# A four-layer graph network on eight cores: first weights split by pieces, eight warming products fewer, waits and engine orders written anew

## The chip, the cores and the metric

The kernel runs on the 8 cores of one Trainium2 chip, and each core works on its own 16 graphs without talking to the others. The metric is the device time in microseconds (us) of one execution, which is that of the slowest core. Each core has TensorE (PE, matrix products into PSUM banks), VectorE (DVE), ScalarE (ACT), GpSimd (POOL) and SyncE (SP), which here only issues DMA transfers. Each engine runs its own instruction list in order, and the engines meet through semaphores.

## The reference, cut to what is computed

128 graphs of 128 nodes with 256 features pass four layers; each layer adds its result to x. All graphs share one adjacency matrix. A layer normalises x, takes the positive part, and then works as follows.

```python
h = maximum(layernorm(x), 0)
# layer 0: an MLP, a GAT over all nodes, a second MLP, a GAT masked by adj
out = relu(h @ mlp1_w + mlp1_b);  res = out            # 256 -> 512
out = elu(gat(out, None, W_fc, a_fc)) + res            # 512 -> 512
out = relu(out @ mlp2_w + mlp2_b);  res = out          # 512 -> 256
x = x + relu(elu(gat(out, adj, W_hand, a_hand)) + res)
# gat: H = inp @ W; e = leaky_relu(H @ a_src + (H @ a_dst).T); elu(softmax(e) @ H)
# layer 1: four heads of the same attention, masked by adj, then elu
# layer 2: four heads of softmax(q k^T / 8) v with weights q, k, v and o
# layer 3: softmax(leaky_relu((h W1)(h W2)^T)) (h W3), masked, then relu
```

## The kernel before

A core handles its graphs as 8 **units** of two (`G = 2`), so that a unit is a tile of 128 partitions (nodes) by 2 x 256. Weights and activations are float32; each float32 product is made as three faster products of a rounded high half and a low half (`three`: high by high, high by low, low by high). So every activation that goes into a product is written twice: ACT copies the high half out of PSUM or SBUF, and DVE subtracts it from the original to get the low half. Weights are split in the same way once, at the start (`weight_hi` on ACT, `weight_lo` on DVE).

Nothing is scheduled by a program: each engine's work is a list of calls written out by hand at the end of its block (`warm(0, 0); warm(0, 1); xt(0); m1(0, 0); xt(1); ...` on PE), and a call names a step and a unit. Steps of different units are woven into each other, so that PE works on one unit while ACT, DVE and POOL prepare another. The names that come up below, for unit u:

- Layer 0: `a_stats`, `a_rstd` (POOL), `a_normalise` make the normalised x; PE transposes it (`xt`); `xt_hi` and `xt_lo` write its halves; `m1(u, 0)` and `m1(u, 1)` are the first MLP, two blocks of 12 products; `h1(u, g)` is the first GAT's product per graph, 12 products of 512 columns; `dots`, `diag` and `s1` make its scores, `less_max`, `exp`, `inverse` and `norm` (POOL) its softmax, `p` its transposes, `v1` its values; then `m2`, `h2`, `s2`, `v2`, `y0` for the second MLP and GAT.
- Layer 1: `bx`, `f_l1`, `nodes`, `s_l1`, a softmax that ends with POOL's `b_norm`, its transposes `bp`, and `v_l1`. Layer 2: `bx(u, 2)`, `qk`, `nodes`, `s_l2`, `bp(u, 2, g)`, `v_l2`, `y_l2`. Layer 3: `x_c`, `g_c`, `h_c`, `s_c`, `p_c` and `y_c`; the last writes out x.
- `fold(0, 0)` and `fold(0, 1)` multiply two weights into one, once; DVE's `folded` splits them.
- `warm` is 20 float32 products of a 128 x 128 identity into bank 7 that nobody reads, at PE's start. A float32 product of two float32 operands is two passes in the trace, so 20 of them are x40.

**Room.** PSUM has 8 banks, and a table (`BANK_JOBS`) lists for each bank which step uses it after which; `claim` makes PE wait until the step before has been read out. SBUF is cut into 54 pages, and `PAGE_TILES` lists the tiles that follow each other in each; `room` makes the writer wait until the tile before is no longer needed. In nearly all steps the wait for room is written ahead of the wait for the step's data. Of an instruction's waits, the compiled program puts the one that is written last ahead of it as an instruction of its own, and the one written first is carried by the instruction itself.

**Weights.** `w_plan` names ten weights, in 256 KB pieces: two of w_mlp1, four of w_fc, two of w_mlp2, one of each other. SP issues the loads in the order x0, w_mlp1, vectors, x1, w_fc, a_fc, x2, w_mlp2, and so on. `weight_hi(0, i)` waits until all pieces of weight i have landed and copies all of them; `weight_lo` does all of them on DVE and raises `w_split` by one per weight; `need_split(u, name)` is what PE waits for. The weights k, v, o and h3 share one landing semaphore.

The lines that the steps below touch: `three` L408 to L410, transposes L419, `warm` L478, `s1` L503, `v1` L518, `v_l1` L598, `s_c` L666 and L670, `y_c` L683 (all PE); `weight_hi` L721, `xt_hi` L728, `m1` L737, `m1_hi` L743, layer 3's `x_c` L882, `lrelu_c` L897 (ACT); `weight_lo` L967, `stats` L1023 to L1027, `normalise` L1032 for all layers, `xt_lo` L1048, `dots` L1073, `x_c_lo` L1215, `less_max_c` L1220 (DVE); `rstd` L1298 and L1300, `norm` L1313, `b_norm` L1323, `norm_c` L1353 (POOL).

## Time and profile before

| | |
|---|---|
| median of 3 runs | 371.57 us (370.22 to 385.78) |
| the profiled execution's own time | 372.02 us |
| its span, core 4, the slowest | 370.2 us |
| the other cores' spans | 366.6 to 369.1 us |
| PE busy | 335.1 us, 90% |
| DVE busy | 289.2 us, 78% |
| ACT busy | 265.5 us, 72% |
| POOL busy | 113.9 us, 31% |
| mean granted clock of PE, core 4 | 0.972 of full speed |

The profile is of one execution on core 4; times count from the span's start. PE is TensorE's products, PEld its weight loads, which overlap them. A row of a timeline or of a list of groups gives the program line, the operation and its tiles (buffer numbers left out), what the time of the row was, and in brackets how long the engine had been idle before it and what ended that wait. PEclk is the clock that TensorE was granted, 1.00 being its full speed.

### The profile page before, as it was taken

The page shows a single profiled execution, that of the slowest core. Times are in us where ns is not written, and L with a number is a line of the kernel's source. Part 1 is how long each engine was busy: PE and PEld are TensorE (multiplying, and loading weights), DVE is VectorE, ACT ScalarE, POOL GpSimd, SP SyncE. Part 2 cuts the span into 40 slices and gives each one's busy share as a digit, 9 for nine tenths or more (in the row PEclk, how much of TensorE's full clock was granted, in tenths as well). Part 3 has the DMA queues.
Part 4 walks back from the last instruction along what each step waited for, and adds up shares of the span by engine and source line. Part 5 has one row for each costly group of instructions (what it writes and reads, how often), then busy time and mean ns, then how long its engine had stood idle before and what let it go on. Part 6 is the DMA issues. An engine that isn't in the chain of part 4 may idle for free. (4 is left out here: it accounts for less than half of the span.)

```text
span 370.2 us, 7652 instructions; the slowest of 8 cores (366.6 to 370.2 us)
## 1 busy us (share of the span) xinstructions
PE 335.1 (90%) x2536; PEld 305.5 (83%) x2536; DVE 289.2 (78%) x779; ACT 265.5 (72%) x776; POOL 113.9 (31%) x154
## 2 busy tenths in 40 slices
...
GB/s 160 314 266 121 3 0 2 1 2 1 2 2 2 1 2 2 1 1 2 2 1 0 3 2 2 1 3 0 2 2 2 2 2 8 79 59 28 6 25 28
DMA packets 5510, 10.53 MB, mean 28 GB/s; under 512 B 736, under 2 KB 864, under 8 KB 5472
## 3 DMA queue, kind: packets, MB, share of 16 engines
...
## 5 line engine op out<-in xcount | busy, mean ns | idle before, releaser
L419 PE MATMUL bank<-ident,page 128*128 128x128 f32 x336 | 47.0, 276 | 16.1 <-DVE page L1032 8.2
L419 PEld LDWEIGHTS bank<-ident,page 128*128 128x128 f32 x336 | 37.4, 141 | 21.9 <-issue 20.4
L1323 POOL TENSOR_TENSOR page<-page,stat 128x512 f32<-128x512 f32 x32 | 33.8, 1059 | 41.6 <-DVE stat L1173 25.9
L408 PE MATMUL bank<-page_f32r,mlp_w_hi 128*128 128x256 f32 x128 | 39.0, 305 | 5.9 <-DVE page_f32r L1048 5.3
L409 PE MATMUL bank<-page_f32r,mlp_w_hi 128*128 128x256 f32 x128 | 37.2, 291 | 0.0
L410 PE MATMUL bank<-page_f32r,mlp_w_lo 128*128 128x256 f32 x128 | 37.2, 291 | 0.0
L1032 DVE TENSOR_SCALAR page<-x,stat 128x256 f32<-128x256 f32 x64 | 32.3, 547 | 6.2 <-POOL stat L1300 5.9
L1298 POOL TENSOR_TENSOR stat<-stat,eps_t 128x2 f32<-128x2 f32 x32 | 9.3, 289 | 85.1 <-DVE stat L1027 85.1
L1313 POOL TENSOR_TENSOR page<-page,stat 128x256 f32<-128x256 f32 x16 | 10.0, 628 | 78.6 <-DVE stat L1089 78.6
L408 PEld LDWEIGHTS bank<-page_f32r,mlp_w_hi 128*128 128x128 f32 x128 | 25.5, 199 | 7.3 <-DVE page_f32r L1048 5.8
L1073 DVE SCALAR_TENSOR_TENSOR page<-page,fc_a 128x512 f32<-128x512 f32 x32 | 23.6, 772 | 4.5 <-ACT page L748 3.5
L408 PE MATMUL bank<-fc_w_hi,page_f32r 128*128 128x512 f32 x64 | 26.3, 412 | 0.0
L843 ACT ACTIVATE page<-page,stat 128x128 f32<-128x128 f32 x64 | 24.9, 402 | 1.8 <-DVE stat L1160 1.8
L409 PEld LDWEIGHTS bank<-page_f32r,mlp_w_hi 128*128 128x128 f32 x128 | 25.6, 200 | 0.1
L410 PEld LDWEIGHTS bank<-page_f32r,mlp_w_lo 128*128 128x128 f32 x128 | 25.6, 200 | 0.0
L409 PE MATMUL bank<-fc_w_lo,page_f32r 128*128 128x512 f32 x64 | 25.2, 394 | 0.0
L410 PE MATMUL bank<-fc_w_hi,page_f32r 128*128 128x512 f32 x64 | 25.1, 392 | 0.0
L1300 POOL TENSOR_TENSOR stat<-stat,pow_t 128x2 f32<-128x2 f32 x32 | 24.2, 757 | 2.5
L843 ACT ACTIVATE page<-bank,stat 128x128 f32<-128x128 f32 x64 | 22.6, 382 | 3.0 <-DVE stat L1164 2.9
L1023 DVE BATCH_NORM_STATS2 stat<-x 128x6 f32<-128x256 f32 x64 | 23.7, 411 | 0.7 <-DMA x<-in_x 0.6
L782 ACT ACTIVATE page<-page 128x512 f32<-128x512 f32 x24 | 15.2, 634 | 6.3 <-DVE page L1095 6.3
L851 ACT ACTIVATE page<-bank 128x512 f32<-128x512 f32 x32 | 18.2, 606 | 1.9 <-PE bank L419 1.7
...
## 6 DMA issues: line engine op xcount, KB each, us to landing
x<-in_x SPq DMA_DIRECT2D x8, 256.0 KB, 10.9
out<-x SPq DMA_DIRECT2D x8, 256.0 KB, 2.1
page<-in_w_mlp SPq DMA_DIRECT2D x4, 256.0 KB, 6.9
page<-in_w_fc SPq DMA_DIRECT2D x4, 256.0 KB, 8.0
...
page<-in_w_hand SPq DMA_DIRECT2D x1, 256.0 KB, 9.5
page<-in_w_l1T SPq DMA_DIRECT2D x1, 256.0 KB, 11.3
```

Of the source, the lines that this page charges most:

```text
L408: nc.tensor.matmul(psum, lhs[0], rhs[0], start=start, stop=False)
L409: nc.tensor.matmul(psum, lhs[0], rhs[1], start=False, stop=False)
L410: return nc.tensor.matmul(psum, lhs[1], rhs[0], start=False, stop=stop)
L419: last = nc.tensor.transpose(psum[:, i * P:(i + 1) * P], s, ident[:, :])
L782: nc.scalar.activation(tile("e", u, k), tile("e", u, k), ACT.Exp).then_inc(elu_step("e2", u, k)[0], 1)
L843: last = nc.scalar.activation(z[:, h * N:(h + 1) * N], src[:, h * N:(h + 1) * N], ACT.Exp, bias=row_max(u)[:, g * HEADS + h:g * HEADS + h ...
L851: nc.scalar.activation(tile(f"bpt{l}", u, g), bank(f"{l}p", u, g)[:, :], ACT.Copy).then_inc(J[f"{l}p"].taken, 1)
L1023: last = nc.vector.bn_stats(st[:, g, :], src[:, g, :])
L1032: last = nc.vector.tensor_scalar(xn[:, g, :], src[:, g, :], mv[:, g, 0:1], rs[:, g:g + 1], ALU.subtract, ALU.mult)
L1073: last = nc.vector.scalar_tensor_tensor(out=unused[:, 0:a.shape[2]], in0=h, scalar=1.0, in1=a[:, k, :], op0=ALU.mult, op1=ALU.mult, accum_ ...
L1300: return nc.gpsimd.tensor_tensor(rs, ve, pow_t[:, :], ALU.pow)
L1323: nc.gpsimd.tensor_tensor(z, z, spread(row_inv(u)[:, g * HEADS:(g + 1) * HEADS]), ALU.mult).then_inc(S[f"b{l}_norm"], 1)
```

## The change

Four things are changed; the arithmetic stays.

**Pieces.** The plan of the weights becomes a list of 15 pieces (`w_parts`). The two pieces of w_mlp1 and the four of w_fc each have a landing semaphore and are split one by one, with one call of `weight_hi` and `weight_lo` per piece. PE waits for a piece when it first uses it, inside `project` and `project_long`. The three pieces of w_mlp2 and w_hand share a semaphore, w_l1 has one, and the five of q, k, v, o and h3 share one. The DMA issues keep their order.

```diff
-        w_plan = [("w_mlp1", mlp1_w, 2), ("w_fc", fc_w, 4), ("w_mlp2", mlp2_w, 2), ("w_hand", hand_w, 1), ("w_l1", l1_w, 1), ("w_q", q_w, 1),
...
-        late_loaded = sem("w_k_v_o_h3_loaded")
...
+        w_parts = [(name, w, slice(c, c + n)) for name, w, n in w_plan for c in range(0, w[0].shape[1], n)]
+        w_loaded = [(sem(f"w_part{i}_loaded"), 16) for i in range(HC + FC)]
+        w_loaded += [(sem("w_mlp2_hand_loaded"), 16 * 3)] * 3 + [(sem("w_l1_loaded"), 16)] + [(sem("w_late_loaded"), 16 * 5)] * 5
+        SPLIT = {(name, c): i + 1 for i, (name, _, cs) in enumerate(w_parts) for c in range(cs.start, cs.stop)}
...
                         for c in range(chunks):
+                            if part and i == 0:
+                                need_split(*part, c)
                             last = three(psum[:, i * T:(i + 1) * T], both(w, ALL, c, slice(m * P, (m + 1) * P)),
...
                 def weight_hi(u, i):
...
-                    act.wait_ge(loaded, count)
-                    for s, part in enumerate(st):
-                        last = nc.scalar.activation(w[0][:, s * per:(s + 1) * per, :], cols(part, per), ACT.Copy)
-                    last.then_inc(w_hi_ready, 1)
+                    _, w, cs = w_parts[i]
+                    act.wait_ge(*w_loaded[i])
+                    nc.scalar.activation(w[0][:, cs, :], cols(tile("w", i), cs.stop - cs.start), ACT.Copy).then_inc(w_hi_ready, 1)
```

**Warming.** 12 products instead of 20.

```diff
-                    for _ in range((12, 8)[k]):
+                    for _ in range((8, 4)[k]):
```

**Waits.** In nearly every step of PE, ACT, DVE and POOL the wait for the data is now written first and the wait for room behind it (`p` keeps its order, and a step with one wait has nothing to change). One step of PE and one of ACT as examples of some sixty:

```diff
                 def bp(u, l, g):
+                    pe.wait_ge(S[f"b{l}_norm"], at(u, G, g))
                     psum = claim(f"{l}p", u, g)
-                    pe.wait_ge(S[f"b{l}_norm"], at(u, G, g))
...
                 def x_c(u):
+                    act.wait_ge(*full("3x", u))
                     room(act, "cin", u, 0)
-                    act.wait_ge(*full("3x", u))
```

**Orders.** The four engines' lists of calls, `BANK_JOBS` and `PAGE_TILES` are written anew. The lists hold the same steps. PE's list at its start and its end:

```diff
-                warm(0, 0); warm(0, 1); xt(0); m1(0, 0); xt(1); m1(0, 1); m1(1, 0); m1(1, 1); h1(0, 0); h1(0, 1); xt(2); xt(3); fold(0, 0)
...
+                warm(0, 0); warm(0, 1); xt(0); m1(0, 0); m1(0, 1); xt(1); m1(1, 0); m1(1, 1); h1(0, 0); h1(0, 1); xt(2); fold(0, 0); xt(3)
+                s1(0); h1(1, 0); h1(1, 1); p(0, 0); m1(2, 0); v1(0, 0); v1(0, 1); m1(2, 1); m1(3, 0); m1(3, 1); s1(1); m2(0, 0); m2(0, 1)
...
-                y_l2(6); v_l1(7); p_c(3); p_c(4); h_c(5); g_c(5); y_c(3); y_c(4); bx(7, 2); x_c(6); s_c(5); qk(7, "2k"); qk(7, "2q"); g_c(6)
-                s_l2(7); p_c(5); nodes(7, 2); y_c(5); h_c(6); s_c(6); bp(7, 2, 0); bp(7, 2, 1); v_l2(7); p_c(6); y_l2(7); y_c(6); x_c(7)
-                g_c(7); h_c(7); s_c(7); p_c(7); y_c(7)
+                y_c(1); y_c(2); y_l2(5); nodes(6, 2); bp(6, 2, 0); bp(6, 2, 1); bp(7, 1, 0); bp(7, 1, 1); v_l2(6); v_l1(7); y_l2(6); s_c(3)
+                s_c(4); h_c(3); h_c(4); x_c(5); x_c(6); bx(7, 2); p_c(3); p_c(4); y_c(3); qk(7, "2k"); qk(7, "2q"); g_c(5); s_l2(7); g_c(6)
+                s_c(5); nodes(7, 2); bp(7, 2, 0); s_c(6); bp(7, 2, 1); y_c(4); v_l2(7); p_c(5); h_c(5); y_l2(7); h_c(6); y_c(5); p_c(6)
+                y_c(6); x_c(7); g_c(7); h_c(7); s_c(7); p_c(7); y_c(7)
```

In the rows of the compiled programs below, ACT starts with the two pieces of w_mlp1 (page1 and page2), then copies unit 0's transposed x (bank0); page3 to page6 are the pieces of w_fc, the rows with `vectors` evict `m1`, and `page26` is m1's high half. ACT's start before:

```order
L721 ACTIVATE mlp1_w_hi<-page1 128x512
L721 ACTIVATE mlp1_w_hi<-page2 128x512
L728 ACTIVATE page13_f32r_62<-bank0 128x512
L721 ACTIVATE fc_w_hi<-page3 128x512
L721 ACTIVATE fc_w_hi<-page4 128x512
L721 ACTIVATE fc_w_hi<-page5 128x512
L721 ACTIVATE fc_w_hi<-page6 128x512
L728 ACTIVATE page23_f32r_72<-bank2 128x512
L737 ACTIVATE page24<-bank1,vectors 128x256 x2
L737 ACTIVATE page25<-bank3,vectors 128x256 x2
L743 ACTIVATE page26_f32r_75<-page24 128x512
```

The same place of the changed kernel, where `bank3` is unit 1's transposed x and bank1 and bank2 are m1(0, 0) and m1(0, 1):

```order
L719 ACTIVATE mlp1_w_hi<-page1 128x512
L719 ACTIVATE mlp1_w_hi<-page2 128x512
L724 ACTIVATE page13_f32r_62<-bank0 128x512
L719 ACTIVATE fc_w_hi<-page3 128x512
L733 ACTIVATE page22<-bank1,vectors 128x256 x2
L719 ACTIVATE fc_w_hi<-page4 128x512
L733 ACTIVATE page24<-bank2,vectors 128x256 x2
L724 ACTIVATE page25_f32r_74<-bank3 128x512
L719 ACTIVATE fc_w_hi<-page5 128x512
L719 ACTIVATE fc_w_hi<-page6 128x512
L739 ACTIVATE page27_f32r_76<-page22 128x512
L739 ACTIVATE page28_f32r_77<-page24 128x512
```

The pieces of w_fc no longer stand together; m1's evictions and unit 1's high half have moved in among them.

DVE at its start before, from the row behind unit 0's normalising (`page10`): `stat1` is the statistics of unit 1, `page22` its normalised x, and the rows with `bank0` and `bank2` among their inputs are the low halves (`xt_lo`) of units 0 and 1:

```order
L967 TENSOR_TENSOR mlp1_w_lo<-page1,mlp1_w_hi 128x512
L967 TENSOR_TENSOR mlp1_w_lo<-page2,mlp1_w_hi 128x512
L1023 BN_STATS stat1<-x1 128x6 x2
L1025 MEMSET carrier 128x1
L1027 BN_AGGR stat1<-stat1 128x2 x2
L1048 SCALAR_TENSOR_TENSOR page19_f32r_68<-bank0,page13_f32r_62 128x512
L1032 TENSOR_SCALAR page22<-x1,stat1 128x256 x2
L967 TENSOR_TENSOR fc_w_lo<-page3,fc_w_hi 128x512
L967 TENSOR_TENSOR fc_w_lo<-page4,fc_w_hi 128x512
L967 TENSOR_TENSOR fc_w_lo<-page5,fc_w_hi 128x512
L967 TENSOR_TENSOR fc_w_lo<-page6,fc_w_hi 128x512
L1048 SCALAR_TENSOR_TENSOR page27_f32r_76<-bank2,page23_f32r_72 128x512
```

And in the changed kernel, where the second normalised x is page23 and unit 1's low half reads bank3:

```order
L960 TENSOR_TENSOR mlp1_w_lo<-page1,mlp1_w_hi 128x512
L1024 TENSOR_SCALAR page10<-x0,stat0 128x256 x2
L960 TENSOR_TENSOR mlp1_w_lo<-page2,mlp1_w_hi 128x512
L1040 SCALAR_TENSOR_TENSOR page15_f32r_64<-bank0,page13_f32r_62 128x512
L1015 BN_STATS stat1<-x1 128x6 x2
L1017 MEMSET carrier 128x1
L1019 BN_AGGR stat1<-stat1 128x2 x2
L960 TENSOR_TENSOR fc_w_lo<-page3,fc_w_hi 128x512
L1024 TENSOR_SCALAR page23<-x1,stat1 128x256 x2
L960 TENSOR_TENSOR fc_w_lo<-page4,fc_w_hi 128x512
L1040 SCALAR_TENSOR_TENSOR page26_f32r_75<-bank3,page25_f32r_74 128x512
L960 TENSOR_TENSOR fc_w_lo<-page5,fc_w_hi 128x512
```

The first piece of w_mlp1 has moved ahead of unit 0's normalising; unit 1's statistics have moved behind unit 0's low half; two of w_fc's four low halves now stand behind unit 1's low half instead of ahead of it.

PE near its end before, from `y_l2(7)`, whose last three products stand first, over `y_c(6)` (L683) and the transposes `x_c(7)` (L419) to the first products of `g_c(7)`:

```order
L408 MATMUL bank<-o_w_hi,page_f32r 128x256
L409 MATMUL bank<-o_w_lo,page_f32r 128x256
L410 MATMUL bank<-o_w_hi,page_f32r 128x256
L683 MATMUL bank<-page 128x256 x2
L419 MATMUL bank<-ident,page 128x128 x4
L408 MATMUL bank<-page_f32r,bil_w_hi 128x256
L409 MATMUL bank<-page_f32r,bil_w_hi 128x256
L410 MATMUL bank<-page_f32r,bil_w_lo 128x256
```

In the changed kernel the same stretch begins with the last three products of `h_c(6)`, and L418 and L684 are the lines of the transposes and of `y_c`:

```order
L407 MATMUL bank<-h_w_hi,page_f32r 128x256
L408 MATMUL bank<-h_w_lo,page_f32r 128x256
L409 MATMUL bank<-h_w_hi,page_f32r 128x256
L684 MATMUL bank<-page 128x256 x2
L418 MATMUL bank<-ident,page 128x128 x2
L684 MATMUL bank<-page 128x256 x2
L418 MATMUL bank<-ident,page 128x128 x4
L407 MATMUL bank<-page_f32r,bil_w_hi 128x256
L408 MATMUL bank<-page_f32r,bil_w_hi 128x256
L409 MATMUL bank<-page_f32r,bil_w_lo 128x256
```

Between y_l2(7) and x_c(7) there are now h_c(6), y_c(5) and p_c(6), which stood earlier, beside y_c(6).

## Rows read from the trace of the kernel before

**Rows 1.** The span by stages, core 4: us, busy us of each engine, PEclk, DMA share, GB/s.

```profile
0.00:45.00 45.00, 37.30 (x212) 34.18 (x213) 32.98 (x104) 23.74 (x49) 6.55 (x21) 0.92 0.62 177
...
100.00:300.00 200.00, 190.29 (x1547) 175.34 (x1546) 173.96 (x455) 161.99 (x497) 77.55 (x94) 1.00 0.01 1
300.00:322.85 22.85, 22.85 (x193) 20.96 (x192) 13.96 (x39) 17.54 (x61) 6.44 (x9) 1.00 0.10 36
...
340.00:370.30 30.30, 16.83 (x104) 13.87 (x102) 7.21 (x19) 8.02 (x24) 5.47 (x7) 0.76 0.07 27
sum 370.30, PE 335.06 PEld 305.46 DVE 289.22 ACT 265.50 POOL 113.91; mean PE 55.84 PEld 50.91 DVE 48.20 ACT 44.25 POOL 18.99
```

**Rows 2.** Timeline of the start, core 4: start us, us, engine, line, operation [idle before, releaser].

```profile
1.17 0.89 SPq L355 DMA_DIRECT2D page<-in_w_mlp  x2
...
1.85 7.56 PE L478 MATMUL bank<-ident 128*128 128x128 f32 x40 [1.85 <-POOL pow_t L1292]
...
5.95 0.74 DVE L1032 TENSOR_SCALAR page<-x,stat 128x256 f32<-128x256 f32 x2 [1.10 <-POOL stat L1300]
...
11.27 0.39 PE L408 MATMUL bank<-page_f32r,mlp_w_hi 128*128 128x256 f32 x1 [1.42 <-DVE page_f32r L1048]
...
13.37 2.19 ACT L721 ACTIVATE fc_w_hi<-page 128x512 fp32r<-128x512 f32 x4 [2.88 <-DMA page<-in_w_fc]
...
18.01 0.68 DVE L1048 SCALAR_TENSOR_TENSOR page_f32r<-bank,page_f32r 128x512 fp32r<-128x512 f32 x1
...
18.75 0.58 PE L408 MATMUL bank<-page_f32r,mlp_w_hi 128*128 128x256 f32 x1 [3.91 <-DVE page_f32r L1048]
...
31.57 0.64 ACT L721 ACTIVATE k_w_hi<-page 128x512 fp32r<-128x512 f32 x1
...
40.28 2.02 PE L518 MATMUL bank<-page 128*128 128x128 f32 x16 [0.52 <-issue]
```

**Rows 3.** The table by stages again, in pieces of five microseconds.

```profile
0.00:5.00 5.00, 3.15 (x14) 3.15 (x15) 2.72 (x19) 1.28 (x1) 1.09 (x11) 1.00 0.60 164
...
20.00:25.00 5.00, 5.00 (x23) 4.81 (x23) 4.33 (x16) 2.28 (x6) 2.25 (x4) 0.51 0.87 270
...
355.00:360.00 5.00, 5.00 (x27) 4.96 (x27) 0.00 (x0) 0.79 (x2) 0.68 (x1) 0.56 0.01 3
```

**Rows 4.** Timeline of the end, core 4: PE's, ACT's and DVE's own rows.

```profile
320.94 1.90 PE L598 MATMUL bank<-page 128*128 128x64 f32 x16
...
339.30 0.47 PE L408 MATMUL bank<-h_w_hi,page_f32r 128*128 128x256 f32 x1
...
340.92 0.28 PE L666 MATMUL bank<-mask_gt,ident_bf 128*128 128x256 bf16 x1
...
352.11 0.67 PE L419 MATMUL bank<-ident,page 128*128 128x128 f32 x4 [2.91 <-DVE page L1032]
...
352.87 0.60 ACT L882 ACTIVATE page_f32r<-bank 128x512 fp32r<-128x512 f32 x1 [6.45 <-PE bank L419]
...
360.83 0.38 ACT L897 ACTIVATE page<-bank 128x256 f32<-128x256 f32 x1 [0.42 <-PE bank L670]
...
361.24 0.42 DVE L1220 TENSOR_REDUCE stat<-page 128x2 f32<-128x256 f32 x1 [6.98 <-ACT page L897]
```

**Rows 5.** DMA issues between 1.1 and 1.5; the last number is us to landing.

```profile
page<-in_w_mlp SPq DMA_DIRECT2D x1, 256.0 KB, 3.5
```

**Rows 6.** The table by stages, core 5, around a clock loss.

```profile
8.50:12.00 3.50, 0.78 (x7) 0.61 (x6) 2.93 (x9) 0.60 (x1) 0.89 (x2) 1.00 0.92 236
12.00:15.50 3.50, 3.50 (x20) 3.50 (x19) 0.57 (x2) 1.32 (x3) 0.00 (x0) 0.52 1.05 398
```

**Rows 7.** PE's waits: for which line, us in total, times, longest us.

```profile
PE bank L419 <- DVE page L1032: 8.2, 9, 2.9
...
PE bank L419 <- POOL page L1323: 2.5, 3, 1.2
...
PE bank L503 <- DVE page L1080: 0.2, 1, 0.2
```

More of the change, by code:

```diff
@@ L702, in _ @@
-                bx(5, 1); bx(4, 2); bp(3, 2, 1); v1(7, 1); s_c(0); f_l1(5); v_l2(3); m2(7, 0); nodes(5, 1); s2(6); s_l1(5, 0); s_l1(5, 1)
-                qk(4, "2q"); y_l2(3); p(6, 1); qk(4, "2k"); nodes(4, 2); v2(6); bp(5, 1, 0); x_c(3); bp(5, 1, 1); p_c(0); s_l2(4); v_l1(5)
-                g_c(3); y0(6); s_c(1); bp(4, 2, 0); m2(7, 1); s_c(2); h_c(0); bx(6, 1); bp(4, 2, 1); p_c(1); bx(5, 2); h2(7); f_l1(6)
-                nodes(6, 1); qk(5, "2q"); v_l2(4); s2(7); s_l1(6, 0); s_l1(6, 1); qk(5, "2k"); y_l2(4); p_c(2); p(7, 1); nodes(5, 2); v2(7)
```

442 lines of the change are left out of this document (218 added, 224 removed), and 153 rows, old and new, of tables (BANK_JOBS, PAGE_TILES).

## The prediction

> **What bounds the kernel now.** I read a table by stages first. TensorE (PE) works 335.1 of the 370.3 us, VectorE (DVE) 289.2, and PE is short of work mostly at the two ends: it idles 7.7 us of the first 45, 9.7 of the 200 from 100 on, none from 300 to 322.85, and 13.5 of the last 30.3, where the granted clock is 0.76 besides [rows 1]. So the time is PE's work, a slow start, a slow end, and some ten microseconds of short stalls between.
>
> Then I followed the start in the timeline. Warming products hold PE from 1.85 to 9.41, though unit 0's normalised x is there at 6.69 [rows 2]. PE then waits 1.42 us for the low half of unit 0's x, and 3.91 us, until 18.75, for that of unit 1 [rows 2]. The second wait is an order on ACT and DVE, not a missing landing: the four high halves of w_fc hold ACT from 13.37 to 15.56, and the low halves go over DVE in one step before unit 1's low half comes at 18.01 [rows 2]. The wait is paid twice: behind it the granted clock is 0.51 [rows 3], so PE does unit 1's m1 at 1.2 GHz instead of 2.4. At the end PE waits 2.91 us for unit 7's normalised x [rows 4], and in the five microseconds from 355 its clock is 0.56 [rows 3].
>
> **The change part by part.** The sum is made against the profiled execution, 372.0 us: a span of 370.2 and 1.8 around it. The median of the runs is 371.6, so the base is 0.4 above it.
>
> *The start.* Four edits act together; the DMA issues keep their order, so landings stay. (a) Eight warming products are 16 of the 40 passes. The first 14 passes fill 3.15 us, 0.225 each [rows 3]; 24 passes then end near 7.25. (b) On DVE the low half of w_mlp1's first piece now stands ahead of a_normalise(0). That piece lands at 1.17 + 3.5 = 4.7 [rows 2, 5]; 0.55 on ACT (a quarter of the 2.19 for four [rows 2]) and 0.68 on DVE (as its row at 18.01) give 5.9, while a_normalise could start at 5.95 anyway: nothing lost, and warming covers 0.5 us more. If the piece landed 2 us later, the transposes and all behind them would come 1.3 us later. (c) Transposes 7.3 to 7.95, high half to 8.6, low half to 9.3: m1(0,0) starts near 9.4, before it was 11.27. (d) m1(0,1) follows with no transposes between: 24 products at 0.13 (twelve take 1.6 [rows 4]) end near 12.4. The transposes of unit 1 end at 13.0; ACT first evicts m1(0,1) (0.8), then come high half and low half (0.65 each): m1(1,0) near 14.6 instead of 18.75. w_fc's pieces are split in gaps of ACT and DVE: the last is landed by 13.37, when ACT was let go [rows 2], and split by 16. So h1(0,0) starts at 17.6, when m1(1,1) ends, and unit 0's 24 products of h1 end at 22.8 (512 columns at full clock as 256 at half: 23 in 5.0 us [rows 3]).
>
> Part is given back at once. s1(0) now stands ahead of h1(1,0), and its diagonal needs ACT's copy of h1(0,1) (0.6), DVE's dots (1.2), folded(0,0) (1.0) and the diagonal (0.4), with DVE busy behind two loads: about 26.9, while PE has work only to 24.6. PE stalls 2.3 us in a place that h1(1,0) covered. From 26.9: s1, h1(1,*) 5.2, p(0,0), m1(2,0) 1.5, so v1(0,0) starts near 34.5 instead of 40.28 [rows 2], with 1.5 us more done (m1(2,0)) and 1.9 less (the second fold, moved later). Net gain 5.3 us; DVE has done as much as before at that point, so the gain is carried on.
>
> New waits: w_mlp2's high half waits for w_hand as well; behind it on ACT stands h1(0,0)'s eviction, due near 20, whose dots have the 2.6 us of h1(0,1) in hand: 0. The q, k, v, o and h3 pieces wait for the last of the five. Four of them had one signal before, and ACT came through it at 31.57 without idling [rows 2]; now it comes near 31, with pt(0,0) and h1(1,1)'s eviction behind. At most 0.5 us, which m1(2,0) covers: 0; beyond that each microsecond is one on v1(0,0).
>
> The clock is the doubt. PE will idle about 1.4, 1.6 and 2.3 us. Idling 1.42 us kept the clock on core 4; on core 5, 2.72 of 3.5 us idle lost it, and the 3.5 us behind were granted 0.52 [rows 6]: half of them, 1.7, is lost. The slowest of eight cores counts, so I take one such loss: **start -3.6**, bounds -5.3 (none) and -1.9 (two).
>
> *The end.* v_l1(7), unit 7's last step of layer 1, ends on PE at 322.8 [rows 4]; 47.4 us follow. The new order puts y_l2(6), s_c(3), s_c(4), h_c(3), h_c(4) and x_c(5) behind it, which stood ahead. With twelve products as 1.6 us [rows 4], s_c as 1.0 and x_c as 0.5 these are 7.0 us of PE work (rounded down, 0.3 of it in overlaps). What follows does not grow by that, since it has idle time. bx(7,2) comes after 7.0 us of work, before after 5.8 (+1.2). p_c(3), p_c(4), y_c(3) before qk(7): +0.3; bp(7,2,0) with less work ahead: +0.3; p_c(5) and h_c(5) before y_l2(7): +0.3. The 3.9 us from y_l2(7)'s end to x_c(7), 2.9 of them idle [rows 4], take h_c(6), y_c(5), p_c(6) and y_c(6): +0. With PE busy there, the 24 products of g_c(7) and h_c(7) run at full clock, 0.13 instead of 0.22: -2.2. Shorter handovers in this chain: -0.8. Sum -0.9. If v_l1(7) comes the whole 7.0 us earlier the end brings -7.9; if chains over other engines hold it where it is, -0.9. PE was busy through all of 300 to 322.85 [rows 1], which speaks for the first; the 9.7 us idle in the middle show that such chains do end PE's waits. I take three quarters: **end -6.0**.
>
> *Waits written the other way round.* Of two waits, the one written first is carried by the instruction and the other stands by itself ahead of it. A step with its data wait alone starts 0.03 us behind its data (less_max_c at 361.24, ACT's row before it ends at 361.21 [rows 4]), m1(1,0), whose bank is free, 0.06 (18.75 behind 18.69 [rows 2]). Where room was written first it was 0.09 (x_c's copy at 352.87 behind 352.78 [rows 4]). So about 0.07 comes off a handover that ends a wait. PE's list of waits has 18 lines with 33 waits (the first, one of the middle and the last are in [rows 7]); four gain nothing (warming, p, two of m1). 29 x 0.07: **handovers -2.0**, bounds 0 (no gain if the bank comes last) and -5 (one or two more on ACT and DVE behind each).
>
> *Order in the middle.* No PE work is added. Counted in PE's work between a step and the one that needs it, links are as before within some 2 us either way; the layer-1 softmax, s_l1 to bp, has 5.3 to 9.8 us, before 6.4 to 11.6. I put it at **0**, bounds -4 and +5.
>
> Sum: 372.0 - 3.6 - 6.0 - 2.0 = **360.4 us**, 3.0% under the median.
>
> **The rivals.**
> *The clock is lost (B).* If the slowest core loses it behind all three gaps, 1.7 us each instead of once, the start brings -0.2 and the time is 363.8. For it: core 5's lost clock. Against: each gap here is shorter than 2.72. The Trainium skill ("TensorE: Matmul & The Clock Gate", Loop structure matters more than you think) calls long waits between matmuls the pattern that goes cold, to half clock; by that rule a change that takes warming products out and leaves gaps goes wrong here. The trace agrees for the gap of 3.91 us, not for that of 1.42.
>
> *The end moves nothing (C).* Chains over ACT, DVE and POOL set v_l1(7), not PE's work. Then the end gives -0.9: 365.5. For it: DVE and POOL end most of PE's waits [rows 7]. Against: PE's full 22.85 us.
>
> *Slower (D).* The layer-1 softmax gets 1 to 2 us less PE work to hide behind in most units. If its true latency is about 9 us, PE stalls some 1.6 us in each of 8 units: 12.8, more than the 11.6 won, 373.2 us. It decides from 1.45 us a unit. For it: three waits on POOL's normalising already, up to 1.2 us [rows 7]. Against: its steps unloaded add to about 5 us.
>
> **How the numbers follow.** Forecast 0.68, B 0.10, C 0.16, D 0.06. The forecast's own range is 355 to 364. To hold eight in ten the range takes in B and most of C, and at the lower end the bounds of end and handovers together: 353.5 to 367. What a measurement of this kernel can tell from no change is about 2%, that is below 364.1 or above 379.0: faster 0.75 (the forecast and most of B), same 0.23, slower 0.02 (D with a stall twice as long).
>
> **What would show it.** Warming ends near 7.3; m1(1,0) starts near 14.6 and v1(0,0) near 34.5; a stall of 2 us before s1(0); v_l1(7) ends between 311 and 314 and some 46.5 us follow; g_c(7) at 0.13 us a product; under 9 us of idle PE in the last 30; x_c's copy 0.03 behind its data. Wrong, if the clock is at half over five microseconds before 30, v_l1(7) ends later than 317, or PE's waits on POOL's layer-1 normalising come to 6 us.

## The result and the profile after

The changed kernel takes 358.25 us (median of 4 runs, 356.81 to 358.68) against 371.61 (370.22 to 385.78): a ratio of 0.9648, 95% interval 0.9622 to 0.9674, 3.5% faster. Runs more than 1.5% above the fastest of their kernel, as the one of 385.78, are slow ones and left out of the ratios. The forecast was 360.4, with a range of 353.5 to 367.0. Run again beside its own variants it took 356.29 (354.59 to 358.49), ratio 0.9589 (0.9529 to 0.9649); why it spreads by 4 us is told below. The profiled execution took 358.04, with core 3 the slowest at 356.3.

The page's first lines, against PE's 335.1 and DVE's 289.2 us before [rows 1]:

```profile
span 356.3 us, 7616 instructions; the slowest of 8 cores (351.1 to 356.3 us)
...
PE 331.6 (93%) x2520; PEld 300.3 (84%) x2520; DVE 285.7 (80%) x779; ACT 262.6 (74%) x776; POOL 116.2 (33%) x154
```

The span is 14.0 us shorter. PE works 3.4 us less (335.06 to 331.6), nearly all of it the eight warming products (7.56 to 4.30 us); the other 10.6 us are waits that are gone. To see where, the table by stages is cut at two points of PE's program that both kernels have: the start of v1(0,0) and the end of v_l1(7). The kernel before, core 4 (stretch, us, then busy time of PE, PEld, DVE, ACT and POOL, PEclk, DMA share, GB/s):

```profile
0.00:40.28 40.28, 32.58 (x172) 29.46 (x173) 28.29 (x95) 20.87 (x43) 6.55 (x21) 0.92 0.69 198
40.28:322.85 282.57, 269.22 (x2135) 247.33 (x2136) 243.56 (x643) 227.08 (x680) 95.09 (x118) 1.00 0.01 4
322.85:370.30 47.45, 33.25 (x231) 28.68 (x229) 17.37 (x43) 17.55 (x53) 12.27 (x15) 0.85 0.08 28
```

The changed kernel, core 3, the same cuts, and below them two stretches of five microseconds of its start:

```profile
0.00:39.93 39.93, 31.12 (x160) 27.16 (x161) 28.72 (x97) 21.18 (x43) 6.44 (x21) 0.87 0.69 200
39.93:309.84 269.91, 262.84 (x2074) 240.00 (x2073) 237.22 (x632) 220.27 (x667) 96.81 (x116) 1.00 0.01 4
309.84:356.30 46.46, 37.66 (x290) 33.20 (x288) 19.73 (x52) 21.16 (x66) 12.92 (x17) 0.93 0.08 29
...
15.00:20.00 5.00, 4.12 (x19) 4.12 (x20) 4.00 (x10) 3.29 (x8) 0.66 (x2) 0.50 1.03 309
...
30.00:35.00 5.00, 4.53 (x13) 3.44 (x14) 5.00 (x13) 1.50 (x6) 0.61 (x1) 0.70 0.14 50
```

| stage | length before | after | difference | PE busy | PE idle |
|---|---|---|---|---|---|
| up to v1(0,0) | 40.28 | 39.93 | -0.35 | 32.58 to 31.12 | 7.70 to 8.81 |
| to the end of v_l1(7) | 282.57 | 269.91 | -12.66 | 269.22 to 262.84 | 13.35 to 7.07 |
| to the end | 47.45 | 46.46 | -0.99 | 33.25 to 37.66 | 14.20 to 8.80 |

On the slowest core the start gives almost nothing. That is this execution's slowest core: over the eight cores v1(0,0) starts between 35.75 and 39.93, in the kernel before between 38.71 and 40.53, and in a second profiled execution of the changed kernel (354.59 us) between 35.09 and 37.69. The middle gives nearly all: 6.4 us of it is PE work, most of it moved behind v_l1(7), and 6.3 us is waiting that has gone. This is so on every core: PE idles 13.3 to 13.4 us in the middle before, 7.0 to 7.7 after. The end took that work in and still got shorter.

The timeline of the changed kernel, core 3, with PE's rows at the start, one row each of ACT and DVE there, and the end:

```profile
1.85 4.30 PE L481 MATMUL bank<-ident 128*128 128x128 f32 x24 [1.85 <-POOL pow_t L1285]
...
8.66 0.39 PE L407 MATMUL bank<-page_f32r,mlp_w_hi 128*128 128x256 f32 x1 [1.41 <-DVE page_f32r L1040]
...
11.76 0.63 ACT L719 ACTIVATE fc_w_hi<-page 128x512 fp32r<-128x512 f32 x1 [3.87 <-DMA page<-in_w_fc]
...
12.42 0.69 DVE L960 TENSOR_TENSOR fc_w_lo<-page,fc_w_hi 128x512 fp32r<-128x512 f32 x1 [2.86 <-ACT fc_w_hi L719]
...
13.81 0.66 PE L418 MATMUL bank<-ident,page 128*128 128x128 f32 x4 [2.03 <-DVE page L1024]
15.88 0.58 PE L407 MATMUL bank<-page_f32r,mlp_w_hi 128*128 128x256 f32 x1 [1.41 <-DVE page_f32r L1040]
...
30.47 0.70 PE L504 MATMUL bank<-page,ones 128*128 128x256 f32 x2 [1.66 <-DVE page L1072]
...
39.93 1.95 PE L519 MATMUL bank<-page 128*128 128x128 f32 x16
...
307.84 2.00 PE L599 MATMUL bank<-page 128*128 128x64 f32 x16
...
319.53 0.47 PE L407 MATMUL bank<-page_f32r,k_w_hi 128*128 128x256 f32 x1
...
340.93 0.60 PE L418 MATMUL bank<-ident,page 128*128 128x128 f32 x4
...
341.56 0.60 ACT L878 ACTIVATE page_f32r<-bank 128x512 fp32r<-128x512 f32 x1 [1.66 <-PE bank L418]
...
342.94 0.39 PE L407 MATMUL bank<-page_f32r,bil_w_hi 128*128 128x256 f32 x1 [1.41 <-DVE page_f32r L1207]
...
345.91 0.28 PE L667 MATMUL bank<-mask_gt,ident_bf 128*128 128x256 bf16 x1
...
349.82 0.69 PE L418 MATMUL bank<-ident,page 128*128 128x128 f32 x2 [2.73 <-POOL page L1346]
350.98 2.07 PE L684 MATMUL bank<-page 128*128 128x256 f32 x4 [0.47 <-ACT page L904]
```

At the start, warming now ends at 6.15, and m1(0,0) begins at 8.66, 2.6 us sooner than the 11.27 of [rows 2]. Unit 1 is no longer held by ACT's four pieces in a row. But DVE has the first low half of w_fc ahead of unit 1's normalising, ACT gets that piece only at 11.76, and DVE stands idle 2.86 us for it; so the transposes of unit 1 come at 13.81 and m1(1,0) at 15.88. PE has idled 1.41, 2.03 and 1.41 us, and the granted clock falls: 0.50 from 15 to 20, which is 1.2 GHz throughout, and, behind a wait of 1.66 us, 0.70 from 30 to 35. v1(0,0) starts at 39.93. At the end the transposes x_c(7) follow y_c(6) without a wait (2.91 before [rows 4]), ACT's copy begins 0.03 us behind them (340.93 + 0.60, 341.56), and g_c(7) and h_c(7) take 2.97 us for 24 products, 0.124 each. What is left are 1.41 us for unit 7's low half and 2.73 for its normalised softmax.

Two lines of PE's waits that answer to [rows 7] (for which line, us in total, times, longest us):

```profile
PE bank L418 <- DVE page L1024: 4.6, 6, 2.0
...
PE bank L418 <- POOL page L1316: 1.0, 2, 0.8
```

PE's waits for DVE's normalising (L1024, before L1032) fell from 8.2 to 4.6 us, those for POOL's layer-1 normalising from 2.5 to 1.0. The spans of two of the cores, with their mean granted clock:

```profile
core 3: 356.3 us, clock 0.976
...
core 6: 351.1 us, clock 0.990
```

The eight cores do the same work; core 6, with the higher clock, started v1(0,0) at 35.75 and was done 5.2 us before core 3, 4.2 of them won by then.

### The profile page after: what moved, and what is told of

Its sections match the earlier page's. It is cut to its first block and busy times, and to the rows that moved or that the text cites. A ratio compares the mean times of both kernels' runs of the same rounds, so it can differ in the third digit from the quotient of the medians.

```text
span 356.3 us, 7616 instructions; the slowest of 8 cores (351.1 to 356.3 us)
## 1 busy us (share of the span) xinstructions
PE 331.6 (93%) x2520; PEld 300.3 (84%) x2520; DVE 285.7 (80%) x779; ACT 262.6 (74%) x776; POOL 116.2 (33%) x154
## 5 line engine op out<-in xcount | busy, mean ns | idle before, releaser
L418 PE MATMUL bank<-ident,page 128*128 128x128 f32 x336 | 47.5, 277 | 8.7 <-DVE page L1024 4.6
L1316 POOL TENSOR_TENSOR page<-page,stat 128x512 f32<-128x512 f32 x32 | 35.8, 1121 | 53.1 <-DVE stat L1161 30.1
L418 PEld LDWEIGHTS bank<-ident,page 128*128 128x128 f32 x336 | 37.5, 141 | 14.0 <-DVE page L1024 7.0
L407 PE MATMUL bank<-page_f32r,mlp_w_hi 128*128 128x256 f32 x128 | 39.9, 312 | 3.0 <-DVE page_f32r L1040 2.8
L408 PE MATMUL bank<-page_f32r,mlp_w_hi 128*128 128x256 f32 x128 | 37.2, 290 | 0.0
L409 PE MATMUL bank<-page_f32r,mlp_w_lo 128*128 128x256 f32 x128 | 37.2, 290 | 0.0
L1291 POOL TENSOR_TENSOR stat<-stat,eps_t 128x2 f32<-128x2 f32 x32 | 8.3, 259 | 88.4 <-DVE stat L1019 88.4
L1306 POOL TENSOR_TENSOR page<-page,stat 128x256 f32<-128x256 f32 x16 | 10.8, 672 | 61.5 <-DVE stat L1081 61.4
L1024 DVE TENSOR_SCALAR page<-x,stat 128x256 f32<-128x256 f32 x64 | 28.2, 482 | 1.9 <-POOL stat L1293 1.6
L407 PE MATMUL bank<-fc_w_hi,page_f32r 128*128 128x512 f32 x64 | 26.9, 420 | 0.0
L409 PE MATMUL bank<-fc_w_hi,page_f32r 128*128 128x512 f32 x64 | 25.7, 401 | 0.0
L1065 DVE SCALAR_TENSOR_TENSOR page<-page,fc_a 128x512 f32<-128x512 f32 x32 | 22.4, 736 | 1.3 <-ACT page L744 1.2
L847 ACT ACTIVATE page<-bank 128x512 f32<-128x512 f32 x32 | 17.8, 605 | 3.8 <-PE bank L418 3.7
L744 ACT ACTIVATE page<-bank 128x512 f32<-128x512 f32 x16 | 9.4, 599 | 12.1 <-PE bank L409 12.0
## 6 DMA issues: line engine op xcount, KB each, us to landing
rows<-in_rows SPq DMA_DIRECT2D x1, 512.0 KB, 11.4
```

The source lines that it names most:

```text
L407: nc.tensor.matmul(psum, lhs[0], rhs[0], start=start, stop=False)
L408: nc.tensor.matmul(psum, lhs[0], rhs[1], start=False, stop=False)
L409: return nc.tensor.matmul(psum, lhs[1], rhs[0], start=False, stop=stop)
L418: last = nc.tensor.transpose(psum[:, i * P:(i + 1) * P], s, ident[:, :])
L847: nc.scalar.activation(tile(f"bpt{l}", u, g), bank(f"{l}p", u, g)[:, :], ACT.Copy).then_inc(J[f"{l}p"].taken, 1)
L1024: last = nc.vector.tensor_scalar(xn[:, g, :], src[:, g, :], mv[:, g, 0:1], rs[:, g:g + 1], ALU.subtract, ALU.mult)
```

## The experiments

Twelve kernels were run, each beside the kernel before, and the changed kernel was once more among them:

> The changed kernel once more, so that its variants have it beside them: 357 to 359 us.

Measured: 356.29 us, a little under what was expected. Its runs and those of the first comparison lie from 354.59 to 358.68, so a variant of it is told apart only where it leaves that span.

### The order of the waits, alone and undone

Data waits first, in the kernel before, in every step that has both waits:

```diff
                 def bp(u, l, g):
+                    pe.wait_ge(S[f"b{l}_norm"], at(u, G, g))
                     psum = claim(f"{l}p", u, g)
-                    pe.wait_ge(S[f"b{l}_norm"], at(u, G, g))
```

> The kernel before with one edit: in every step the data wait is written ahead of the wait for room, orders and tables untouched. Theory H (handovers): each handover that ends a wait gets 0.06 to 0.07 us shorter, on PE and on the engines that feed it; the waits between v1(0,0) and the end of v_l1(7), 13.3 us idle on PE before, fall by 3 to 6 us and the time by 3 to 6 us, to about 366 to 368. My prediction's own term for it was -2.0. Rival O (order): the new order took the 6.2 us of idle out of the middle, and this edit alone gives under 1 us, 370.5 to 372.

Measured: 368.63 us, ratio 0.9918 (0.9898 to 0.9938), 2.8 us less, just short of theory H's 3 to 6. The stretch from v1(0,0) to the end of v_l1(7), core 2:

```profile
40.52:322.52 282.00, 270.72 (x2135) 249.00 (x2136) 243.87 (x644) 227.09 (x680) 95.86 (x118) 0.99 0.01 4
```

PE's idle time in it is 282.00 - 270.72 = 11.3 us, before 13.35; on the other seven cores it is 11.5. The reverse, the same edit backwards in the changed kernel:

> The changed kernel with one edit: the wait for room is written ahead of the data wait again in every step. Theory H (handovers): 3 to 6 us more, and PE's idle time between v1(0,0) and the end of v_l1(7) goes from 7.1 us to 10 or more. My prediction's term was 2.0. Rival O (order): under 1 us more, idle 7 to 8.

Measured: 360.57 us, ratio 0.9697 (0.9644 to 0.9751), 4.3 us above the changed kernel beside it and 2.3 above its first median. The same stretch, core 5:

```profile
40.52:312.44 271.92, 263.56 (x2074) 240.15 (x2073) 237.46 (x632) 220.41 (x667) 96.29 (x116) 1.00 0.01 4
```

Idle time is 8.4 us, in the changed kernel 7.1; on the other cores it is 8.3 to 8.4 against 7.0 to 7.1, with one at 7.7. So both theories have a part: the order of the waits takes 1.3 to 2.1 us out of the middle, the new order of the steps 4.2 (11.3 to 7.1) to 5.0 (13.35 to 8.4).

### The pieces, alone and in their places

The kernel before with w_fc and w_mlp1 landed and split by pieces, the calls left where the whole weights stood; w_mlp2 and w_hand come to share a landing signal here, as in the changed kernel. ACT's line:

```diff
-                weight_hi(0, 0); xt_hi(0); weight_hi(0, 1); xt_hi(1); m1(0, 0); m1(0, 1); m1_hi(0, 0); weight_hi(0, 2); weight_hi(0, 3)
+                weight_hi(0, 0); weight_hi(0, 1); xt_hi(0); weight_hi(0, 2); weight_hi(0, 3); weight_hi(0, 4); weight_hi(0, 5); xt_hi(1); m1(0, 0); m1(0, 1); m1_hi(0, 0); weight_hi(0, 6); weight_hi(0, 7); weight_hi(0, 8)
```

> The kernel before with one edit: w_mlp1 and w_fc get a landing semaphore per piece and are split piece by piece, at the places where the whole weights stood; order, warming and waits as before. Theory P (pieces alone suffice): ACT no longer waits for the last piece of w_fc at 13.37 before it touches the first, unit 1's low half is there near 15.4 instead of 18.7, PE's wait of 3.91 us shrinks to about 0.6 and the clock stays up: 3 to 5 us less, about 367 to 368.5. Rival Q (the order decides): the four pieces still stand ahead of unit 1's halves on ACT and DVE, and the last lands near 13.4 anyway: 0 to 1.5 us less, 370 to 371.6.

Measured: 373.53 us, ratio 1.0056 (1.0031 to 1.0080): 2.1 us slower, which neither theory had. Timeline, core 4, PE, ACT and DVE:

```profile
15.46 0.38 PE L408 MATMUL bank<-page_f32r,mlp_w_hi 128*128 128x256 f32 x1 [0.69 <-DVE page_f32r L1042]
...
20.32 0.17 DVE L1008 TENSOR_SCALAR vectors<-vectors 128x2 f32<-128x2 f32 x1 [4.91 <-DMA page<-in_adj]
...
21.31 1.15 ACT L720 ACTIVATE mlp_w_hi<-page 128x512 fp32r<-128x512 f32 x2 [5.14 <-DMA page<-in_w_hand]
...
24.28 0.79 PE L408 MATMUL bank<-fc_w_hi,page_f32r 128*128 128x512 f32 x1 [5.69 <-DVE page_f32r L1048]
```

Unit 1's wait is down to 0.69 us and m1(1,0) at 15.46, as theory P said. Then ACT comes to w_mlp2's high half at 16.17 (21.31 - 5.14), finds that w_hand, which shares its landing signal, has not landed, and stands 5.14 us with m1's second high half and unit 1's evictions behind it; DVE stands 4.91 us for adj. h1(0,0) waits 5.69 us for the low half that comes out of the two, and 2.6 to 4.7 us on the other seven cores. The shared signal is not the whole of it: w_hand's own copy stands ahead of m1's second high half on ACT's list in any case, and DVE's wait is for adj alone. What was won ahead of m1(1,0) is lost again two steps later. If the place of these two steps is the cause, moving them to where the changed kernel has them should bring the gain out. One of the lines, DVE's:

```diff
-xt_lo(1); input_consts(0); m1_lo(0, 0); m1_lo(0, 1); a_stats(2); a_stats(3); m1_lo(1, 0); a_normalise(2)
+xt_lo(1); m1_lo(0, 0); m1_lo(0, 1); a_stats(2); a_stats(3); m1_lo(1, 0); input_consts(0); a_normalise(2)
```

> The pieces alone took unit 1's wait from 3.91 to 0.69 us on the core read, but made a new one of 5.69 ahead of h1(0,0), behind the shared landing of w_mlp2 and w_hand on ACT and of adj on DVE. Here the same kernel with those steps moved out of the way, to the places that they have in the changed kernel: the high halves of w_mlp2 and w_hand behind m1's last high half, those of q, k, v, o, h3 behind the first softmax's exponentials, input_consts behind m1_lo(1,0); PE's order stays that of before. Theory P2 (pieces and places together make the start): h1(0,0) starts near 19, v1(0,0) near 36 to 37, 3 to 4 us earlier than before: 367.5 to 368.5. Rival Q2 (the start is not carried on): PE runs into the next chain, and the time is within 1 us of before.

Measured: 369.70 us, ratio 0.9944 (0.9921 to 0.9968), some 2 us less than before. Two of PE's rows on core 1, the slowest:

```profile
24.39 0.63 PE L419 MATMUL bank<-ident,page 128*128 128x128 f32 x4 [1.46 <-DVE page L1027]
...
38.17 2.02 PE L520 MATMUL bank<-page 128*128 128x128 f32 x16 [1.55 <-ACT page L746]
```

Against the run with the steps in their old place this is 3.8 us less, so their place was the cause of the loss. On the slowest core two shorter waits are left ahead of v1(0,0), which starts at 38.17 instead of 40.28. P2's mechanism is there, at half its price: the seven other cores start v1(0,0) between 35.4 and 37.2, and the slowest one counts.

With the data waits first and 12 warming products as well:

> The kernel before with everything but the new orders of the middle and the end: pieces with their steps moved as in the run beside this one, data waits first, 12 warming products. If the parts add, start (-3 to -4) and handovers (-2.8, as measured alone) give 364.5 to 366; what is left to the changed kernel's 356.3 to 358.3, some 8 us, is then the new order of the middle and the end. Rival: the shorter start makes the handovers worth more or less, outside 363.5 to 367.

Measured: 366.47 us, ratio 0.9873 (0.9843 to 0.9903), 4.7 us less by the ratio, half a microsecond above what was expected and inside the rival's bounds. By the ratios, 2.1 for the pieces in their places (0.9944) and 3.0 for the waits (0.9918) add to 5.1, so the parts add within their uncertainty, and the warming products bring nothing that shows. From 366.5 to the changed kernel's 356.3 to 358.3 there are 8 to 10 us, which only the new order of the steps, with its tables of banks and pages, is left to explain. The trace shows where they lie: from v1(0,0) to the end of v_l1(7) PE idles 11.4 to 11.6 us on this kernel's eight cores and 7.0 to 7.7 on the changed kernel's, while v1(0,0) starts between 35.01 and 37.66, no later than with the new order.

The pieces' own landing, undone in the changed kernel:

```diff
-        w_loaded = [(sem(f"w_part{i}_loaded"), 16) for i in range(HC + FC)]
+        w_loaded = [(sem("w_mlp1_loaded"), 16 * FC)] * FC + [(sem("w_fc_loaded"), 16 * HC)] * HC
```

> The changed kernel with one edit: all pieces of w_mlp1 share a landing semaphore again, and so do the four of w_fc; they are still split one by one, at the same places. ACT then stops at the first piece of w_fc until the fourth has landed, near 13.4, and m1(0,0)'s eviction stands behind it. Theory P (the landing of a piece matters): m1(1,0) comes 2 to 3 us later, near 17.5, with a longer wait and a lower clock: 2 to 4 us more than the changed kernel, 359 to 361. Rival Q: order alone makes the start, under 1 us more.

Measured: 357.95 us, ratio 0.9632 (0.9608 to 0.9656), inside the span of the changed kernel: not told apart, as rival Q has it. Core 3:

```profile
7.22 1.15 ACT L719 ACTIVATE mlp_w_hi<-page 128x512 fp32r<-128x512 f32 x2 [5.20 <-DMA page<-in_w_mlp]
...
9.28 1.11 PE L418 MATMUL bank<-ident,page 128*128 128x128 f32 x4 [3.10 <-DVE page L1024]
...
18.49 0.39 PE L407 MATMUL bank<-page_f32r,mlp_w_hi 128*128 128x256 f32 x1 [1.71 <-DVE page_f32r L1040]
```

Here ACT waits 5.20 us for both pieces, and DVE's low half of the first, which stands ahead of unit 0's normalising, with it: the transposes come at 9.28, and m1(1,0) at 18.49 instead of 15.88. But the first product of m1(1,0) takes 0.39 us here and 0.58 in the changed kernel. The table in pieces of five microseconds on this core says why:

```profile
10.00:15.00 5.00, 3.59 (x17) 3.19 (x16) 2.85 (x9) 1.46 (x3) 0.89 (x2) 0.50 1.03 332
15.00:20.00 5.00, 3.29 (x27) 3.05 (x27) 3.04 (x6) 4.54 (x10) 0.00 (x0) 1.00 1.00 314
```

The clock is at 0.50 from 10 to 15 and back at 1.00 from 15 to 20, where the changed kernel had 0.50. The delay is paid back by the clock, and v1(0,0) starts at 39.95, in the changed kernel at 39.93. So on this core the piecewise landing moved the loss of clock rather than taking time out. Over the eight cores v1(0,0) starts at 38.4 on average here, at 37.8 and 36.4 in the changed kernel's two profiled executions: a small gain from the pieces is possible, and not shown.

### Warming and filling

20 warming products again in the changed kernel:

> The changed kernel with one edit: 20 warming products again instead of 12. Theory W (they stand in the way): warming ends near 9.3 instead of 6.2, xt(0) and all behind it come 2 to 2.7 us later, and the clock falls behind the later gaps as often: 1 to 2.5 us more. Rival K (the clock): longer warming keeps the clock through the first MLP, where the slowest core has 10.2 us at half clock before v1(0,0): 2 to 3 us less on the slowest core, which outweighs the delay: 0 to 1 us less.

Measured: 357.14 us, ratio 0.9598 (0.9526 to 0.9671): no difference that shows. With runs 4 us apart, theory W's 1 us more can't be told from rival K's none.

Products that nobody reads, in the bank that the waiting step has claimed, while PE waits at the start:

```diff
                 def xt(u):
+                    if u == 1:
+                        keep_busy(claim("xt", u), 3)
...
                 def m1(u, j):
+                    if u < 2 and j == 0:
+                        keep_busy(claim("m1", u, j), (3, 3)[u])
                     pe.wait_ge(*taken("xt", u))
...
                 def s1(u):
+                    if u == 0:
+                        keep_busy(claim("s1", u), 3)
                     pe.wait_ge(S["a1_diag"], at(u, 1, 0))
```

> The changed kernel with one edit: while PE waits at the start it makes products of the identity that nobody reads, in the bank that the waiting step has claimed: 3 each before m1(0,0), xt(1), m1(1,0) and s1(0), about 1.1 us each. Theory K (the clock): the gaps of 1.4 to 2.0 us cost the slowest core 10.2 us at half clock, 5.1 us of work, and others 3.4 us; with the gaps filled the low clock at the start is under 3.5 us on all cores: 2 to 4 us less than the changed kernel, 354 to 356. Rival: the clock falls anyway, and where a gap is shorter than 1.1 us the filling is late: 0 to 1.5 us more.

Measured: 354.06 us (353.72 to 354.83), ratio 0.9529 (0.9485 to 0.9572). The stretch from 5 to 35 us on core 3 of the changed kernel, with the columns of the stages above:

```profile
5.00:35.00 30.00, 23.05 (x120) 19.80 (x119) 22.64 (x67) 15.48 (x34) 4.33 (x8) 0.84 0.80 239
```

The same stretch and core of the filled kernel:

```profile
5.00:35.00 30.00, 25.67 (x164) 22.38 (x164) 24.81 (x76) 18.72 (x41) 7.37 (x11) 1.00 0.82 241
```

The shortest and the longest span among the filled kernel's cores:

```profile
core 0: 349.5 us, clock 0.995
...
core 3: 351.9 us, clock 0.992
```

In the filled kernel the granted clock in this stretch is 1.00 on all eight cores; in the changed kernel it was 0.83 to 0.94 (0.89 to 1.00 in its second profiled execution), in the kernel before 0.89 on all. v1(0,0) now starts between 34.41 and 35.92 on all cores, on average 4.6 us sooner than in the kernel before. Theory K holds: the cores' spans draw together and the runs too. The same at both ends:

> The changed kernel with products of the identity that nobody reads in its gaps: at the start as in the run before (3 each ahead of m1(0,0), xt(1), m1(1,0) and s1(0), about 1.1 us each), and at the end 3 ahead of g_c(7), which waits 1.41 us, and 5 ahead of p_c(7), which waits 2.73. Theory K (the clock): with the start filled alone all cores kept the clock there, and still ended with 2.7 to 7.0 us at half clock, in which the last product y_c(7) takes 2.1 us instead of some 1.0; filled at both ends, that low stretch shrinks to under 3.5 us on all cores: about 1 us less than filled at the start alone, 352.5 to 353.5, and 3 to 4 us less than the changed kernel. Rival: the clock falls at the end anyway, because the gap of PE's last steps stays: 353.7 to 354.8, as filled at the start alone.

Measured: 353.95 us (353.62 to 355.28), ratio 0.9531 (0.9508 to 0.9555), as filled at the start alone, and not theory K's 352.5 to 353.5. y_c(7), in PE's timeline of the end on core 2, takes 1.26 us where it took 2.07 on the changed kernel's core 3:

```profile
349.05 1.26 PE L698 MATMUL bank<-page 128*128 128x256 f32 x4 [0.47 <-ACT page L918]
```

Over the cores it takes 1.13 us on four, 1.26 to 1.46 on three and 2.07 on one; filled at the start alone it took 1.13 on two and 2.07 or 2.08 on six. So the filling does act on the clock at the end, which is worth less than a microsecond there. But in the profiled execution two cores were granted 0.94 between 5 and 35 all the same, and these were among the slowest (352.6 and 353.5). All ten runs of the two filled kernels lie at or below 355.28; of the changed kernel's eight all but one (354.59) lie above. The filled kernel is the fastest found, 4.7% under the kernel before.

### The end, alone and undone

In the kernel before, y_l2(6), s_c(3), s_c(4) and x_c(5) moved behind v_l1(7), with the steps that answer to them:

```diff
-y_c(2); s_c(3); v_l2(6); s_c(4); bp(7, 1, 0); x_c(5); bp(7, 1, 1)
-                y_l2(6); v_l1(7); p_c(3);
+y_c(2); v_l2(6); bp(7, 1, 0); bp(7, 1, 1)
+                v_l1(7); y_l2(6); s_c(3); s_c(4); x_c(5); p_c(3);
```

> The kernel before with one edit: y_l2(6), s_c(3), s_c(4) and x_c(5) stand behind v_l1(7) on PE, with the steps that answer to them on ACT, DVE and POOL; nothing else. That is 4.1 us of PE work (1.6 + 2 x 1.0 + 0.5). Theory E (the end step of my prediction): PE is full ahead of v_l1(7) and idle behind it, so v_l1(7) ends 4 us earlier, near 319, what follows stays at 46 to 47 us, and the time falls by 3 to 4.5 us, to 367 to 369. Rival C (the chains over the other engines set v_l1(7), or the tail grows by what is moved into it): -0.5 to +0.5, 371 to 372.

Measured: 381.82 us, ratio 1.0272 (1.0246 to 1.0297), 10 us slower, which neither theory had. PE's timeline on core 5, around the end of v_l1(7):

```profile
318.71 0.63 PE L419 MATMUL bank<-ident,page 128*128 128x128 f32 x4 [1.05 <-POOL page L1323]
320.17 2.74 PE L598 MATMUL bank<-page 128*128 128x64 f32 x16 [0.84 <-ACT page L851]
...
331.29 0.56 PE L419 MATMUL bank<-ident,page 128*128 128x128 f32 x2 [2.04 <-POOL page L1353]
332.53 0.66 PE L419 MATMUL bank<-ident,page 128*128 128x128 f32 x2 [0.68 <-POOL page L1353]
```

The table by stages of the same core:

```profile
300.00:322.85 22.85, 19.74 (x155) 17.48 (x155) 11.20 (x27) 14.57 (x50) 5.02 (x6) 0.96 0.10 36
...
330.00:340.00 10.00, 8.04 (x37) 7.45 (x38) 2.89 (x8) 3.40 (x10) 4.25 (x5) 0.66 0.00 0
```

v_l1(7) ends at 322.9, no sooner. Where PE had been busy for all of 22.85 us [rows 1] it now works 19.74: the moved steps had covered the waits for unit 7's softmax, and with them gone those waits open. So rival C's mechanism is real in the old order, and theory E fails there. The 10 us come behind it, ahead of the k products of unit 7's layer 2 (the first of `qk(7)`). The kernel before, core 4:

```profile
330.91 0.36 PE L408 MATMUL bank<-page_f32r,k_w_hi 128*128 128x256 f32 x1 [0.22 <-DVE page_f32r L1138]
```

This run, core 5:

```profile
342.15 0.36 PE L408 MATMUL bank<-page_f32r,k_w_hi 128*128 128x256 f32 x1 [0.22 <-DVE page_f32r L1138]
```

They begin 8.1 us behind v_l1(7) before and 19.2 here; from there to the end of the span it is 39.3 us before and 37.5 here. In between PE has the moved steps, then p_c(3), which comes before its softmax is done: PE waits 2.04 us, 0.68 more for p_c(4), and the clock is 0.66 in the ten microseconds from 330. All this stands ahead of bx(7,2). In the changed kernel p_c(3) and p_c(4) stand behind bx(7,2), and the same products begin at 319.53, 9.7 us behind v_l1(7). So this run joins the move to an order behind v_l1(7) that the changed kernel does not have, and its loss says nothing against the move there.

The reverse, four of the moved steps put back in the changed kernel:

```diff
-bp(6, 2, 0); bp(6, 2, 1); bp(7, 1, 0); bp(7, 1, 1); v_l2(6); v_l1(7); y_l2(6); s_c(3); s_c(4); h_c(3); h_c(4); x_c(5);
+bp(6, 2, 0); bp(6, 2, 1); s_c(3); s_c(4); h_c(3); bp(7, 1, 0); h_c(4); bp(7, 1, 1); v_l2(6); v_l1(7); y_l2(6); x_c(5);
```

> The changed kernel with one edit: s_c(3), s_c(4), h_c(3) and h_c(4), 5.2 us of PE work (2 x 1.0 + 2 x 1.6), stand ahead of v_l1(7) again, with their evictions on ACT. Theory E: PE has under 1 us idle in the 20 us ahead of v_l1(7), so it ends 5 us later, near 311.5; behind it the chain of unit 7 over ACT, DVE and POOL is as long as before, 45 us, and its waits open up: 4 to 5 us more, 360.5 to 363. Rival C (as moving such steps in the kernel before suggests, where v_l1(7) ended no earlier for it): unit 7's layer 1 sets v_l1(7), the steps fit ahead of it, 1 us more at most.

Measured: 363.26 us, ratio 0.9783 (0.9752 to 0.9814), 5.0 to 7.0 us above the changed kernel. PE's timeline on core 7, v_l1(7) and the transposes of x_c(5):

```profile
312.22 2.00 PE L599 MATMUL bank<-page 128*128 128x64 f32 x16
...
319.90 0.66 PE L418 MATMUL bank<-ident,page 128*128 128x128 f32 x4 [3.76 <-DVE page L1024]
```

The stretch from v_l1(7)'s end to 330 on this core:

```profile
314.22:330.00 15.78, 10.97 (x63) 9.74 (x63) 9.06 (x25) 5.99 (x18) 6.80 (x9) 0.78 0.05 17
```

v_l1(7) ends at 314.2, 4.4 us later than in the changed kernel (5.6 counted from v1(0,0), which this core starts 1.2 us sooner), and behind it the transposes of x_c(5) find no data: PE idles 3.76 us, 0.94 more ahead of x_c(6), and the granted clock is 0.78 over these sixteen microseconds. Theory E holds, and a little more than it asked: with these steps ahead of v_l1(7) it comes later by about their work, and the wait behind it, which they fill in the changed kernel, stands open.

## Why the prediction was right, point by point

The time came out 2.1 us under the forecast, by a sum in which one term was too large and another missing. That the two nearly cancel is luck: on the profiled core the start gave 3.3 us less than its term, and the order in the middle 4.2 to 5.0 us that the sum had at nothing. One of the prediction's own signs of being wrong came, the clock at half over five microseconds before 30.

- **The end** (-6.0): right. Undoing most of it costs 5.0 to 7.0 us. v_l1(7) ends at 309.84, a little before the forecast's 311 to 314, since the middle lost waits as well; 46.5 us follow, forecast 46.5; g_c(7) runs at 0.124 us a product, forecast 0.13; the idle time in these 46.5 is 8.8 us, forecast under 9 in the last 30. My reason for it, that PE is busy through all of 300 to 322.85, was not enough: the run that moved such steps in the old order started from the same busy PE, and v_l1(7) came no sooner. The new order has unit 7's layer-1 scores at 298.60, before at 309.07, so that its softmax is ready in time; this would explain the difference, and it was not tried alone.
- **Handovers** (-2.0): right in kind, a little small. Alone they gave 2.8 us, undone 2.3 to 4.3. x_c's copy starts 0.03 us behind its data, as forecast. A part is in the sum twice: the 29 handovers are those of the whole span, and the end's sum had 0.8 for its own.
- **The start** (-3.6): too large. The step that failed is "I take one such loss": on the slowest core the granted clock was 0.50 from 15 to 20 and 0.70 from 30 to 35, 0.87 over the whole start, which is 10.2 us at half clock where one loss was 3.5, and the start gave 0.35 us. This is what rival B said for the start, though not at its time, since the middle paid. How often the clock is lost differs from core to core and from one execution to the next: in the second profiled one v1(0,0) came at 37.69 at the latest, 2.6 us sooner than on the slowest core before. A second miss is "the transposes of unit 1 end at 13.0": they ended at 14.5, because DVE waited for w_fc's first piece ahead of unit 1's normalising, a wait that the sum did not list. Warming ended at 6.15 where 7.3 was forecast (4.30 us for 24 passes, 0.18 each, not the 0.225 of the first 14), the stall before s1(0) was 1.66 us, forecast 2. v1(0,0) was forecast near 34.5; over the eight cores it came between 35.75 and 39.93.
- **Order in the middle** (0): this is the missing term. The new order took 4.2 to 5.0 us of PE's waits out. I counted work between links and found them "as before within some 2 us either way", and that is no price for waits of 0.2 to 1.5 us each: in the middle the list of PE's waits has twenty of them before and eleven after.
- **D, the slower rival**: refuted; POOL's layer-1 normalising ends 1.0 us of waits, not 12.8. **C**: refuted for the changed kernel; in the old order v_l1(7) did stay where it was. On core 3 the clock was 0.50 from 15 to 20 behind three gaps of 1.41, 2.03 and 1.41 us, and on core 1 it stayed at 1.00 up to 25 behind three of 1.41 to 1.42. The Trainium skill ("TensorE: Matmul & The Clock Gate", Loop structure matters more than you think) says that PE goes cold when a long wait stands between matmuls; the wait of 3.91 us in the kernel before agrees, 0.51 behind it [rows 3], but the rule does not say which of these shorter waits lose the clock. The lost clock did not make this change go wrong, and filling the gaps was worth 2 to 4 us.
